# The forward transform stage of a two-layer image kernel, rebuilt around one 64-column weight tile and a lagged schedule

## The diff under test

The group norm's scale is multiplied into the weights once an image, and its offset becomes a column that two small products give and that is added as the bias when the result is moved. One weight tile of 64 columns holds both former ones. A chunk is eight products: four over 128 rows of the array, and four over 64 rows, each in its own quadrant. One ScalarE instruction moves the chunk's result, and four transposes turn it. The row transforms of an image are spread over the next image's chunks, one piece a chunk. The polar form is cut into two fields (2048 and 1040 elements a partition), laid behind pieces of the next two images; an angle's sign is used in a product after a changed order of steps. `cat0` becomes a plain (16, 128, 128) array per image.

```diff
+def lagged(eng, B, body):
+    body(0, None, None)
+    if B > 1:
+        body(1, 0, None)
+    if B > 2:
+        with eng.Fori(2, B) as b:
+            body(b, b - 1, b - 2)
+    body(None, B - 1, B - 2 if B > 1 else None)
+    body(None, None, B - 1)
...
+    M = PAD + 2 * FC
...
+    wA, wB = sb("w1A", [CA, M]), sb("w1B", [2 * CB, M])
+    sA, sB = sb("f_sA", [CA, M]), sb("f_sB", [2 * CB, M])
...
+    xA, xB = sb("fxA", [CA, XS, PX]), sb("fxB", [2 * CB, XS, PX // 2])
+    s = sb("f_s", [128, 2, 2, 256])
...
+            def shift(b):
+                pe.wait_ge(scaled, (b + 1) * 3)
+                for g in range(2):
+                    dst = pW[64 * g:64 * g + M, 0:1]
+                    pe.matmul(dst, wA[:], gcur[:, 2:3], start=True, stop=False, skip_group_check=True)
+                    mm = pe.matmul(dst, wB[0:CB, :], gcur[0:CB, 3:4], start=False, stop=True, skip_group_check=True)
+                mm.then_inc(shifted, 1)
             def chunk(b, i):
-                s, g = i % 2, b * NCH + i
-                pe.wait_ge(x_ready, g + 1)
-
-                for p, (w, v), done, moved in ((pX, (w0A, w0B), x0_done, x0_moved), (pY, (wA, wB), x1_done, x1_moved)):
-
-                    at_least(pe, moved, g - 1)
-                    for half, (wh, x) in enumerate(((w, xA), (v, xB))):
-                        for q in range(128 // PAD):
-                            mm = pe.matmul(p[s][q * PAD:(q + 1) * PAD, 0:QP], wh[:], x[:, i % XS, q * QP:(q + 1) * QP],
-                                           start=(half == 0), stop=(half == 1), skip_group_check=True)
-                    mm.then_inc(done, 1)
+                g = b * NCH + i
+                p = pX[i % 2]
+                pe.wait_ge(f_x[i % XS], 48 * (b * (NCH // XS) + i // XS + 1))
+                at_least(pe, x_moved, g - 1)
+                for h in range(2):
+                    for e in range(2):
+                        rows = xA[:, i % XS, 512 * h:512 * h + 512].rearrange("p (r g w) -> p g r w", r=2, g=2)[:, e]
+                        pe.matmul(p[64 * e:64 * e + M, h, 0:256], sA[:], rows, start=True, stop=False, skip_group_check=True)
+                for e in range(2):
+                    for h in range(2):
+                        rows = xB[CB * h:CB * h + CB, i % XS, :].rearrange("p (r g w) -> p g r w", r=2, g=2)[:, e]
+                        mm = pe.matmul(p[64 * e:64 * e + M, h, 0:256], sB[CB * h:CB * h + CB, :], rows, start=False, stop=True,
+                                       skip_group_check=True)
+                mm.then_inc(x_done, 1)
...
+                for q in range(4):
+                    mm = pe.transpose(pT[:, q * 128:(q + 1) * 128], s[:, i % 2, q // 2, (q % 2) * W:(q % 2 + 1) * W], eye[:])
                 mm.then_inc(row_done, 1)
...
+            def row(b, n):
+                k, c, part = row_piece(n)
+                out = pF[n % 2][:, 0:PIECE[k]]
+                if n == 0:
+                    pe.wait_ge(f_moved, b * FP + NC)
+                at_least(pe, f_moved, b * FP + NC + n - 1)
+                pe.matmul(out, rws[k][:, 0, :], chan(half, part, k, c, 4), start=True, stop=False)
+                pe.matmul(out, rws[k][:, 1 if part else 2, :], chan(half, 1 - part, k, c, 4), start=False,
+                          stop=True).then_inc(f_done, 1)
+            def body(b, turned, old):
+                if b is not None:
+                    shift(b)
                 for i in range(NCH):
-                    chunk(b, i)
-                    if i:
+                    if b is not None:
+                        chunk(b, i)
+                    if b is not None and i:
                         turn(b, i - 1)
-                turn(b, NCH - 1)
-                transforms(b)
-
-
-            pe.matmul(pW[:, 0:PAD], wf[:, 0:CA], wc[:], start=True, stop=True).then_inc(w_done, 1)
-            pe.matmul(pW[0:CB, PAD:2 * PAD], wf[:, CA:C], wc[:], start=True, stop=True).then_inc(w_done, 1)
+                    if turned is not None:
+                        row(turned, i)
+                if b is not None:
+                    turn(b, NCH - 1)
+                    columns(b)
...
+            def scale_weights(b):
+                g = gn1[:, b, :] if isinstance(b, int) else gn1[:, bass.ds(b, 1), :].rearrange("p o s -> p (o s)")
+                at_least(act, x_done, b * NCH)
+                at_least(act, shifted, b)
+                act.activation(gcur[:], g, ACT.Copy).then_inc(scaled, 1)
+                act.wait_ge(scaled, b * 3 + 1)
+                for j, (dst, w) in enumerate(((sA, wA), (sB, wB))):
+                    act.activation(dst[:], w[:], ACT.Copy, scale=gcur[:, j:j + 1]).then_inc(scaled, 1)
+            def take_offset(b):
+                act.wait_ge(shifted, b + 1)
+                act.activation(fb[:], pW[:, 0:1], ACT.Identity, bias=bc[:, 0:1]).then_inc(offset, 1)
+                act.wait_ge(offset, b + 1)
...
+                act.activation(s[:, i % 2], pX[i % 2][:, :, 0:256], ACT.Identity, bias=fb[:, 0:1]).then_inc(x_moved, 1)
...
+            def root(b, k):
+                f = FIELD[k]
+                act.wait_ge(pol_v[k], b * PV + 1)
+                act.activation(sq2[:, 1, f], Z[:, 1, f], ACT.Copy).then_inc(pol_a[k], 1)
...
+            def body(b, turned, old):
+                if b is not None:
+                    scale_weights(b)
+                    take_offset(b)
                 for i in range(NCH):
-                    if i + 1 < NCH:
-                        chunk(b, i + 1)
-                    move(b, i)
-                    if i:
+                    if b is not None:
+                        move(b, i)
+                    if b is not None and i:
                         move_turned(b, i - 1)
-                    if before is not None and i == 0:
-                        squares(before)
-                    if before is not None and i == 2:
-                        root(before)
-                move_turned(b, NCH - 1)
-                move_spectra(b, before)
-
-            def last(b):
-                squares(b)
-                root(b)
-                angle(b)
-
-            by_image(act, B, body, last)
+                    if turned is not None:
+                        move_row(turned, i)
+                    if old is not None and i == 1:
+                        root(old, 1)
+                    if old is not None and i == 3:
+                        angle(old, 0)
+                    if turned is not None and i == 7:
+                        squares(turned, 0)
+                    if turned is not None and i == 8:
+                        root(turned, 0)
+                    if old is not None and i == 9:
+                        angle(old, 1)
+                if b is not None:
+                    move_turned(b, NCH - 1)
+                    move_columns(b)
+                if turned is not None:
+                    squares(turned, 1)
...
+            def signs(b, k):
+                f = FIELD[k]
+                dve.wait_ge(pol_a[k], b * PA + 2)
+                step(dve.tensor_tensor(sq2[:, 0, f], sq2[:, 0, f], sq2[:, 1, f], ALU.add), b, k, 1)
+                step(dve.tensor_scalar(t2[:, f], Z[:, 0, f], 0.0, None, ALU.is_lt), b, k, 2)
+                step(dve.tensor_scalar(t1[:, f], Z[:, 1, f], 0.0, 2 * PI, ALU.is_ge, ALU.mult), b, k, 3)
+                at_least(dve, pha_out[k], b * 16 * RB)
+                step(dve.scalar_tensor_tensor(out=ph[:, f], in0=t1[:, f], scalar=-PI, in1=t2[:, f], op0=ALU.add,
+                                              op1=ALU.mult), b, k, 4)
+            def magnitude(b, k):
+                f = FIELD[k]
+                dve.wait_ge(pol_a[k], b * PA + 5)
+                step(dve.tensor_scalar(t1[:, f], mg[:, f], TINY, None, ALU.max), b, k, 5)
+                step(dve.reciprocal(t1[:, f], t1[:, f]), b, k, 6)
+                step(dve.scalar_tensor_tensor(out=t1[:, f], in0=sq2[:, 0, f], scalar=0.5, in1=t1[:, f], op0=ALU.mult,
+                                              op1=ALU.mult), b, k, 7)
+                step(dve.scalar_tensor_tensor(out=mg[:, f], in0=mg[:, f], scalar=0.5, in1=t1[:, f], op0=ALU.mult,
+                                              op1=ALU.add), b, k, 8)
+            def ratio(b, k):
+                f = FIELD[k]
+                step(dve.scalar_tensor_tensor(out=t1[:, f], in0=ab[:, f], scalar=TINY, in1=mg[:, f], op0=ALU.max,
+                                              op1=ALU.add), b, k, 9)
+                step(dve.reciprocal(t2[:, f], t1[:, f]), b, k, 10)
+                step(dve.tensor_tensor(t2[:, f], sq2[:, 1, f], t2[:, f], ALU.mult), b, k, 11)
+            def phase(b, k):
+                f = FIELD[k]
+                step(dve.tensor_scalar(ab[:, f], ph[:, f], 0.0, 4.0, ALU.is_equal, ALU.mult), b, k, 12)
+                dve.wait_ge(pol_a[k], b * PA + 6)
+                step(dve.scalar_tensor_tensor(out=t2[:, f], in0=ab[:, f], scalar=-2.0, in1=t2[:, f], op0=ALU.add,
```

(196 more changed lines are left out.)

64 lines of the change are left out of this document (9 added, 55 removed).

## The program it belongs to

```python
x = x + _L0_conv_ref(_gn(x), ...)      # attention layer
x = x + _L1_conv_ref(_gn(x), ...)      # spectral layer

# _L1_conv_ref, _forward (its input x is already normed):
x1 = _c1x1(x, conv1_w)                          # 192 -> 48 channels
x_0, x_05, x_1 = x1[:, :16], x1[:, 16:32], x1[:, 32:48]
Fre = _frft2d(x_05.astype(C64), angle)          # fractional Fourier, both axes
mag, pha = jnp.abs(Fre), jnp.angle(Fre)
...                                             # mix of mag and pha
ifrft = jnp.abs(_frft2d(Fre_out, -angle))
fre = jnp.fft.rfft2(x_1)
fm, fp = jnp.abs(fre), jnp.angle(fre)
...
x_0o = _c1x1(x_0, conv_0_w, conv_0_b)
return _c1x1(jnp.concatenate([x_0o, ifrft, x_1o], axis=1), conv2_w)
```

## Baseline

| what | us |
|---|---|
| profiled execution, time / span | 8474.33 / 8472.8 |
| PE / DVE / ACT busy in the span | 7511.3 / 6954.1 / 3740.8 |
| first chunk loaded in `forward` | 6017.8 |
| first load of `mix` | 7097.0 |
| 6100 to 7000: the four groups of L1159, PE busy | 111.9, 111.4, 110.7, 110.1 |
| 6100 to 7000: row transforms (L1192, L1193), PE busy | 66.9, 65.4, 39.1, 38.5 |
| 6100 to 7000: column transforms (L1181), PE busy | 65.6, 39.2 |

### One profiled run, no edit

The page is one execution under the profiler, slowest core; times in us unless marked ns, Lnnn a source line. Parts: engine busy times, 40 slices in busy tenths (PEclk is TensorE's granted clock), DMA queues, the critical chain, the costliest instruction groups (busy, mean ns, idle before and its releaser), DMA issues. The chain is left out here.

```text
span 8472.8 us, 134338 instructions
## 1 busy us (share of the span) xinstructions
PE 7511.3 (89%) x49332; PEld 4399.9 (52%) x49332; DVE 6954.1 (82%) x6558; ACT 3740.8 (44%) x5957; POOL 556.6 (7%) x990
## 2 busy tenths in 40 slices
PE   5888999999999999999999999999888883977777
PEld 3555555555555555555555555556333331444444
DVE  7999999999899999989999998996166556734445
ACT  2444444444444444444444444443477761321111
POOL 0000000000000000000000000000012221001111
PEclk9999999999999999999999999999877666988888
DMA  4111222222232232222222221222556543669998
GB/s 112 56 53 48 89 87 76 82 88 87 68 92 88 60 98 82 80 78 80 87 76 82 88 80 56 69 69 91 158 147 168 134 119 89 152 159 276 279 291 300
DMA packets 520687, 947.29 MB, mean 112 GB/s; under 512 B 120845, under 2 KB 312766, under 8 KB 500286
## 3 DMA queue, kind: packets, MB, share of 16 engines
q1 hardware_dynamic: 446526, 666.31, 28.4%
q0 software_dynamic: 72064, 272.95, 10.2%
q10 hardware_dynamic: 1536, 0.53, 0.0%
HBM read 586.86 MB, written 285.47 MB: 103 GB/s over the span
## 5 line engine op out<-in xcount | busy, mean ns | idle before, releaser
L781 DVE SCALAR_TENSOR_TENSOR dwo<-y,wdw,dwo 128x1016 f32<-128x1016 f32 (+1 forms) x4096 | 4902.7, 1270 | 92.4 <-ACT dwo L574 92.4
L312 PE MATMUL py<-xA,wqA 128*128 128x512 f32 (+1 forms) x2720 | 1282.7, 594 | 67.6 <-ACT yn L602 27.2
L367 PEld LDWEIGHTS pV<-band,yv 128*128 128x128 f32 x9216 | 1204.4, 191 | 184.4 <-issue 134.0
L367 PE MATMUL pV<-band,yv 128*128 128x192 f32 (+2 forms) x9216 | 1238.3, 294 | 29.2 <-ACT vT L606 27.1
L564 ACT ACTIVATE y<-py 128x512 f32<-128x512 f32 (+1 forms) x1088 | 565.1, 570 | 1033.4 <-PE py L318 1033.4
L318 PE MATMUL py<-xB,wqB 64*128 64x512 f32 (+2 forms) x2720 | 759.2, 620 | 0.0
L340 PE MATMUL pS<-dwo 64*128 64x128 f32 x8192 | 580.0, 297 | 171.4 <-DVE dwo L781 171.4
L312 PEld LDWEIGHTS py<-xA,wqA 128*128 128x128 f32 x2720 | 467.3, 194 | 498.7 <-issue 397.2
L656 ACT ACTIVATE sq<-dwo 128x1024 f32<-128x1024 f32 x512 | 540.1, 1055 | 364.0 <-DVE dwo L781 189.7
L340 PEld LDWEIGHTS pS<-dwo 64*128 64x128 f32 x8192 | 531.7, 206 | 298.0 <-DVE dwo L781 261.2
L574 ACT ACTIVATE dwo<-y,wdw 128x1024 f32<-128x1024 f32 x512 | 558.9, 1145 | 0.0
(11 more groups left out here) (212 smaller groups left out, 8143.9 us busy)
## 6 DMA issues: line engine op xcount, KB each, us to landing
rA<-x_in SPq DMA_DIRECT2D x138, 512.0 KB, 4.4
x<-rA SPq DMA_DIRECT2D x128, 512.0 KB, 2.9
fxA<-x SPq DMA_DIRECT2D x128, 512.0 KB, 4.2
pxA<-x SPq DMA_DIRECT2D x64, 1024.0 KB, 8.7
out<-pxA POOLq DMA_DIRECT2D x64, 1024.0 KB, 8.0
yv<-yn SPq DMA_DIRECT2D x2016, 32.0 KB, 1.9
xA<-x_in SPq DMA_DIRECT2D x112, 512.0 KB, 3.9
sA<-x_in POOLq DMA_DIRECT2D x112, 512.0 KB, 4.0
```

Source lines behind the costliest of these rows:

```text
L312: pe.matmul(py[m][:, 0:k * W], wqA[:, t * 128:t * 128 + 128], xA[s][:, (r0 - first) * W:(r0 - first + k) * W], start=True, stop=False)
L367: mm = pe.matmul(pV[:, at:at + part.stop - part.start], block[:, dw:dw + W], band[:, n, dw, part], start=(c == 0 and dw == 0 and part.stop ...
L781: dve.scalar_tensor_tensor(out=out, in0=y[:, t, dh:dh + R, lo + dw - 1:hi + dw - 1], scalar=wdw[:, t, 3 * dh + dw:3 * dh + dw + 1], in1=ou ...
```

## On the chip

Change in run time: -2.6%.

The changed kernel takes 8257.39 us (8245.77 to 8276.46), against 8481.8 us before: a ratio of 0.974, with a 95% interval of 0.9704 to 0.9777. The profiled execution's span is 8252.6 us, 220.2 us less than before; `forward` gives 211.6 us of them.

What follows compares the result with a forecast made beforehand. ScalarE and TensorE were taken to pace the forward stage's chunks. A 65 us first image, seven at 85 us and a 115 us tail made 775 us, some 300 us less: 8200 us predicted, range 8130 to 8310 us.

Steps and rivals of the forecast that it cites:

- a forward stage of 775 us: Forward stage: predicted to fall from 1079 us to 775 us, some 300 us less.
- all three parts of the sum: Forward stage: first image without row transforms about 65 us, seven images at 85 us, tail about 115 us.
- ScalarE's 39 us: Image's chunks: dropping two norm passes of 2.44 us a chunk takes 39 us an image off ScalarE, leaving about 55.
- The slow clock: Image's chunks: products wait for the norm passes, then run slowly at a granted clock of 0.65.
- The estimate of 25 to 38 us an image for the products: TensorE products: 63 us an image falls to 25 to 38 us, with 16 instead of 32 instructions a chunk.
- The 5 to 10 us more for four transposes instead of two: TensorE transposes: four in place of two add 5 to 10 us to its image time.
- The next pace: Image after the change: TensorE (80 to 95 us) and VectorE (73, some 80 with waits) together set it near 85 us.
- The first image and the tail: Ends of forward: first image about 65 us; tail about 115 us, as the last row transforms run beside polar work.
- The plain layout: Last stage: the plain layout of the first channels may give a few us more.
- The other side: Forward images: split polar steps, row pieces, ScalarE's order wait mutually, quadrants don't overlap; 120 us an image, 8490 us total.

## Review

### Why the prediction came out near, and which of its steps failed

The forecast was 8200 us with a range of 8130 to 8310; the changed kernel took 8257 us, inside it. The forecast rested on a forward stage of 775 us; the trace has 867.6 us. That the time came out near is in part the width of the range: 304 us off a kernel of 8488 us would have been 8184 us, the forecast was set 16 us above that without a term for it, and all three parts of the sum (first image, seven images, tail) were too low, by 10.8, 60.4 and 21.4 us.

**The main cause.** An image fell from 121.3 to 93.6 us, and seven images make 193.6 of the 211.6 us by which the stage got shorter. No one part of the change carries it. Put back singly in the changed kernel, the row pieces behind the columns cost 15.4 us an image, the norm passes on ScalarE 8.2, the 32-column products 6.8, and the polar form in one piece 1.7; together 32.1 us, where the whole change gives 27.7, so that they lean on one another a little. The largest share is the row pieces laid between the chunks: 27 us of row work now runs while chunks wait, instead of behind the columns. Part of it is the wait for a slot: with four slots instead of two for a chunk's moved result, in both kernels, the pieces behind the columns cost 8.7 us. Before, ScalarE and TensorE both needed nearly the chunk's time (3.9 us for ScalarE's norm passes and moves, 4.66 us for TensorE at the lower clock), so relief of ScalarE alone (the kernel before with nothing but the norm folded) gave 7.3 us an image.

**ScalarE's 39 us.** The forecast took 39 us an image of norm passes (2.44 us a chunk) off ScalarE and left it 55 us. That came so (259.83 busy us in 4.7 images, 55 us an image), but the time that it gave was 7.3 us an image on the old kernel and 8.2 us in the new one. On the old kernel TensorE stood right behind ScalarE, at 4.66 us a chunk.

**The slow clock.** It was said that the products wait for the norm "and then run slowly, at a granted clock of 0.65". The waits were not the reason, and 0.65 is the mean of a window of 100 us. In the kernel before the clock was 0.50 from 6282 to 6300 us, where TensorE had no gap, and 1.00 from 6304 to 6320 us, where it waited for the norm in between (12.38 busy us of 16). With the norm folded on the old kernel TensorE had no gap in 23 us, and the clock was 0.50, 1.2 GHz; a chunk's products took 4.04 us. The changed kernel's chunks run at 1.00 where nothing holds them. The estimate of 25 to 38 us an image for the products held: 31 us, against 63. The 5 to 10 us more for four transposes instead of two did not come: they took 10.8 us an image, against 10.1, at 292 instead of 414 ns each.

**The next pace.** "Near 85 us by TensorE and VectorE together" failed by 8.6 us an image, 60 of the 93 us by which the stage was missed. TensorE was busy 73 us an image, less than the 80 to 95 us that were counted (344.95 of 440 us). VectorE had its work as said (340.84 busy us of 440, 73 us an image, where 73 were counted), but idled 20 us an image (52.6 us for ScalarE's root and 49.1 us for the angle's store, in five images). The pace came from a new wait: ScalarE waited 64.4 us in five images for the store of the first channels to free one of the two slots that hold a chunk's moved result. 42.7 us of that are five waits right behind eight stores of the polar form (magnitude or angle of a field), which GpSimd takes 4.7 us to issue ahead of the chunk's store. But two slots were too few without them as well: in the first image, where there is no polar store yet, ScalarE waited 22.2 us for the store. With four slots an image took 85.9 us and the kernel 8202.84 us. The Trainium skill's page "Perfetto Trace Analysis", section "Optimization Strategy", says that gaps which repeat can mean that there is not room enough for the next tile; these runs agree, with 54.6 us from two more slots. Folding the norm into the weights brought a wait of its own, which the forecast did not have either: TensorE waited 21.9 us in five images for ScalarE to scale an image's weights.

**The first image and the tail.** A first image of 65 us and a tail of 115 us were forecast, which is, with the columns of 15 us moved from the one to the other, 50 us up to the first columns and 130 us from the last columns on. They took 60.8 and 151.4 us. In the first image the slots held the chunks; with four it took 54.0 us. The tail was mis-sized: the last row pieces run beside the polar work, but wait for ScalarE, which stands in line behind VectorE's steps (10.67 and 9.03 us before two pieces), and VectorE has the polar work of two half-finished images to do. The halves do pay there: with the polar form in one piece the tail was 188.9 us.

**The plain layout** was given a few us in the last stage. From the first load of `mix` to the end the time fell from 1375.8 to 1367.9 us, but with the old products and the old layout in the changed kernel it was 1364.6 us, and in the other runs between 1367.7 and 1374.4. No share of it is shown.

**The other side** (the split polar steps, the row pieces and ScalarE's fixed order wait for one another, and an image stays at 120 us) did not come. That parts would wait for one another was right, but the wait that ate most of the 8.6 us, for a slot behind the store (7.7 us came back with four slots), was not among those it named.

Left open: what the row pieces laid between the chunks give on the kernel before, alone, and what another order of GpSimd's stores gives with two slots. Neither was tried.

### What to carry to other kernels

Where two engines need nearly the same time for a step, taking work off one shows the other: before a forecast, work out the busy time of the second engine at the clock that its rows show, not at the clock that it might have. Work from another stage, laid between the steps of a stream with waits, costs less than its own time; and when a stream gets faster, count the slots of its smallest buffer against the time that its store takes to free one, and look at what is issued ahead of that store.

### What the runs showed of the hardware that was not expected

TensorE's granted clock was 0.50 through 23 us in which the record shows it without a gap, on products of 32 columns, in the kernel before with only the norm folded. Of the 512 sets of eight such products in that run, 429 ran at the lower level (1.08 us each in the record) and 82 at the higher (0.64 us). With the old products in the changed kernel, where row pieces of 128 by 128 lie between the chunks, 397 of 512 ran at the higher level (sets 0.57 instead of 1.01 us apart); in that run's first image, which has no row pieces, none but the last reached it.

But neither the width of the tile nor the row pieces settle it. With only the norm folded the clock also rose to 1.00 with no gap ahead of it and only the two transposes a chunk between the products, and stayed there from 6881 to 6895 us:

```profile
6887.61 0.64 PE L1162 MATMUL fpX<-fxA,v10A 128*32 128x256 f32 x8
6888.18 0.64 PE L1162 MATMUL fpX<-fxB,v10B 64*32 64x256 f32 x8
6888.75 0.64 PE L1162 MATMUL fpY<-fxA,v1A 128*32 128x256 f32 x8
6889.32 0.64 PE L1162 MATMUL fpY<-fxB,v1B 64*32 64x256 f32 x8
6889.89 0.44 PE L1172 MATMUL fpT<-f_eye,f_s 128*128 128x128 f32 x2
```

What raised it there is not shown. The 64-column products stood at 1.00 with no row pieces between them, in this window of the changed kernel with the row pieces together behind the columns:

```profile
6335.00:6342.00 7.00, 6.33 (x64) 2.92 (x56) 0.35 (x1) 1.94 (x3) 2.07 (x4) 1.00 0.77 227
```

The Trainium skill's page "TensorE: Matmul & The Clock Gate", section "Part 1: The HAM clock gate (the "warmup" mystery)", has the same two levels, 1.2 and 2.4 GHz, and gives the lower one to an idle array. The levels agree; but here a stretch without an idle gap stood at the lower one, and the measurement decides. By the page, folding the norm alone would have brought a chunk's products to four sets of 0.57 us; in most chunks they took four of 1.01.
